# Routing the second layer's experts in two halves, and another order for the quantised layer's norms

## The chip, the cores and the metric

The kernel runs on one core of one Trainium2 chip. The metric is the device time of one execution in microseconds (us). Three runs of the kernel before gave 511.44, 512.49 and 512.89 us, so the median is 512.49 us.

## What is computed

Eight sub-layers follow one another on 8 batches of 256 tokens with 128 channels in float32. Each adds its result to x and normalises the sum ("LN" below). The reference, cut to its frame and to the two sub-layers that the change touches most:

```python
x = _layernorm(x + L0_attn(x)); x = _layernorm(x + L0_ffn(x))
x = _layernorm(x + L1_attn(x)); x = _layernorm(x + L1_ffn(x))   # L1_ffn: experts
x = _layernorm(x + L2_attn(x)); x = _layernorm(x + L2_ffn(x))   # L2_ffn: quantised
x = _layernorm(x + L3_attn(x)); x = _layernorm(x + L3_ffn(x))

# L1_ffn, 8 experts, 2 per token, capacity 80 per batch and expert
probs = softmax(x @ gate_w.T);  expert_mask = one_hot(top_k(probs, 2))
count = cumsum(expert_mask, axis=1)                  # place in the expert's queue
combine = (probs * kept)[..., None] * one_hot(place)
dispatch = (combine != 0)
d = einsum('bsm,bsec->ebcm', x, dispatch)            # gather
y = einsum('ebcm,bsec->bsm', (silu(d @ w1) * (d @ w3)) @ w2, combine)

# L2_ffn
xn = (x - mu) * rsqrt(var + 1e-3) * ln_gamma + ln_beta
w_q = clip(round(weight / (mean|weight| + EPS)), -1, 1)
gamma = max(|xn|)                                    # over all of xn
y = (clip(xn * 128 / gamma, ...) @ w_q) * (gamma * beta / 128)
```

## The kernel before, in words

All of x stays on chip as `x_tok`: 16 tiles of 128 tokens, in 4 chunks `c` of 4 tiles (2 batches each). Each engine has one program in a fixed, hand-written order; semaphores (`wait_ge`, `then_inc`) are all that joins them. No scheduler moves anything: an instruction starts when those ahead of it on its engine have started and its semaphores have come. The layers are numbered 0 to 7; layer 2 is L1_attn, 3 the experts, 4 L2_attn, 5 the quantised layer, 6 L3_attn, 7 L3_ffn.

One LN runs over three engines, chunk by chunk. VectorE (DVE) adds the layer's result in PSUM to x and takes mean and variance (`ln_stats`, lines 1113, 1115, 1118). GpSimd (POOL) makes `rstd = (var + eps)^-0.5` and `nmr = -mean*rstd` in four small instructions (`normaliser`, lines 569 to 572). Then the tiles are scaled, by VectorE (line 1123, which takes the mean and `rstd` and not `nmr`) or, in the layers of `BURST`, mostly by ScalarE (ACT, line 753, which takes `nmr`). TensorE (PE) transposes the chunk (`x_transpose`, line 1543) and ScalarE copies it out as `xT` (line 748).

Layer 2 is a loop over the 8 batches on PE: `gram_keys` (1703), `head_products` (1713), every second batch `sum_heads` (1695), and after the loop `heads_out` for the 4 chunks (1730). During the loop VectorE adds up 64 terms of layer 4's kernel (`kernel_terms`, 1218), two instructions each. Then come LN 2, the router (1754), a chain of 15 small VectorE instructions that picks the top two experts for all 16 tiles (1239 to 1254), the counts on PE (1778 to 1780), and for each tile a 0/1 dispatch matrix on VectorE (`dispatch`, 1267) and the combine weights on POOL (635). PE gathers the tokens of a batch (1794) and transposes its two combine tiles (`comb_transpose`, 1804). Both matrices have rings of 4 tiles. Between the first and the second gather stands `ssm_spectrum` (1743, 1746), which transforms layer 4's kernel; its result is copied out by ScalarE (875). Line 1847 starts the experts. `keep_clock` (1735) is matmuls whose result nobody reads.

Layer 5 needs two norms of the same statistics: `rstd2`, `nmr2` (POOL, 668 to 671), which make `xh` (DVE `bit_norm` for chunks 0 and 1, ACT `bit_apply` for 2 and 3), and layer 4's own LN (POOL 673, 674; DVE `ln_apply(4, c)`). The transposed `xh` is copied out (`xnT_out`, 926), its largest magnitude is found (`bit_max` 1327, 1361, then PE 1949, DVE 1363, PE 1952, DVE 1367), and the quantised product follows (1371, 1959, 1097).

The end of layer 6 and the start of layer 7: `add_d(7)` (1462) makes the last gated y, POOL multiplies it (718), PE transposes it (`y_transpose`, 2061), ACT copies it out and `out3(3)` (2074) is the last product of layer 6; `key(0)` (2149, 2150) and `receptance` (2158, 2160) are layer 7's first products.

## Time and profile before

| | us |
|---|---|
| median of three runs | 512.49 |
| the profiled execution, its own time | 513.3 |
| its span in the profile | 511.6 |
| PE busy | 457.4 (89%) |
| DVE busy | 314.8 (62%) |
| ACT busy | 208.3 (41%) |
| POOL busy | 207.5 (41%) |

Matmuls are pipelined, so a busy PE may also be a PE at a low clock or one whose matmuls overlap; the waits and the chain of work tell more than the share. The trace's times are microseconds from the start of the span. Between the span and the execution's own time lie 1.7 us that no record shows. In that execution the mean granted clock of TensorE was 0.986 of full speed: it was at the upper of its two levels (2.4 GHz) nearly everywhere, and at the lower one (1.2 GHz) in two places, around 365 to 371 us and around 481 to 484 us.

### The profile page before, as it was taken

How to read it: one execution, taken by the hardware profiler on the slowest of the kernel's cores; microseconds unless marked ns; L12 is line 12 of the kernel's file. 1: busy time of each engine (PE TensorE's matmuls, PEld its weight loads, DVE VectorE, ACT ScalarE, POOL GpSimd, SP SyncE). 2: the span in 40 equal slices, each digit the busy share in tenths (PEclk: the TensorE clock that was granted, in tenths of full speed). 3: DMA queues.
4: the chain of work that ended last, by engine and by line, in shares of the span. 5: the costliest groups of instructions: out<-in, count | busy, mean ns of one | idle time of the engine just before them, and what ended most of it. 6: DMA issues, size and time to landing. Idle time of an engine off the chain costs nothing.

```text
span 511.6 us, 7370 instructions
## 1 busy us (share of the span) xinstructions
PE 457.4 (89%) x2543; PEld 323.7 (63%) x2543; DVE 314.8 (62%) x850; ACT 208.3 (41%) x411; POOL 207.5 (41%) x264
## 2 busy tenths in 40 slices
PE   4878899899989899999999999989589989999793
PEld 2547578667765676666666679658256646666672
DVE  1687717199665794333333314697686979977485
ACT  1334633694341256333333222102334963563335
POOL 2596598000050697000000003596441326885424
PEclk9999999999999999999999999999799999999898
DMA  5930000400000000222222000000000000000002
GB/s 120 284 79 1 1 1 1 119 2 2 0 1 0 1 1 1 56 64 59 59 60 59 3 0 1 2 0 2 0 1 0 1 1 0 1 2 1 1 1 83
DMA packets 24813, 13.71 MB, mean 27 GB/s; under 512 B 7100, under 2 KB 24392, under 8 KB 24776
## 3 DMA queue, kind: packets, MB, share of 16 engines
q1 hardware_dynamic: 24776, 13.24, 9.8%
q8 instruction: 21, 0.34, 0.3%
q14 instruction: 16, 0.13, 0.1%
HBM read 12.18 MB, written 1.05 MB: 26 GB/s over the span
## 4 chain that ended last, share of the span: by engine, by line
PE 61%; DVE 16%; POOL 8%; issue 6%; ACT 5%; DMA 2%; SPq 1%; POOLq 0%; ACTq 0%; DVEq 0%
PE ps L1847 6%; PE ps L1817 5%; PE ps L1851 4%; PE ps L1876 4%; PE ps L1695 3%; DVE arena_b L1385 3%; PE ps L1656 3%; PE ps L1649 3%; PE ps L1713 3%; PE ps L1703 3%; PE ps L1794 2%; PE ps L1543 2%; DVE arena_a L1314 2%; PE ps L2041 2%; PE ps L1571 2%
## 5 line engine op out<-in xcount | busy, mean ns | idle before, releaser
L569 POOL TENSOR_SCALAR nmr<-mv 128x4 f32<-128x4 f32 x28 | 6.8, 242 | 199.9 <-DVE mv L1118 198.9
L1294 DVE TENSOR_TENSOR arena_a<-ps,arena_b 128x320 f32<-128x320 f32 (+1 forms) x64 | 31.4, 491 | 64.4 <-PE ps L1851 53.3
L897 ACT ACTIVATE arena_b<-ps 128x320 f32<-128x320 f32 (+1 forms) x64 | 27.9, 436 | 59.0 <-PE ps L1847 58.8
L1847 PE MATMUL ps<-arena_b,arena_a 128*128 128x320 f32 x128 | 46.1, 443 | 2.2 <-DVE arena_a L1294 1.0
L1113 DVE TENSOR_TENSOR x_tok<-ps,x_tok 128x512 f32<-128x512 f32 x20 | 13.6, 680 | 41.9 <-PE ps L1876 20.1
L1123 DVE TENSOR_SCALAR x_tok<-x_tok,mv,rstd 128x128 f32<-128x128 f32 x92 | 29.0, 378 | 16.4 <-POOL nmr L572 15.5
L635 POOL TENSOR_TENSOR arena_a<-arena_a 128x640 f32<-128x640 f32 x16 | 27.4, 1747 | 17.1 <-DVE arena_a L1267 12.5
L1851 PE MATMUL ps<-arena_b,arena_a 128*128 128x320 f32 x96 | 33.7, 432 | 0.0
L1847 PEld LDWEIGHTS ps<-arena_b,arena_a 128*128 128x128 f32 x128 | 22.8, 189 | 16.6 <-issue 7.0
L1218 DVE SCALAR_TENSOR_TENSOR arena_a<-arena_a 128x128 f32<-128x128 f32 x126 | 33.2, 340 | 0.0
L571 POOL TENSOR_TENSOR rstd<-rstd,mhalf 128x4 f32<-128x4 f32 x28 | 30.3, 1084 | 2.3
L1735 PE MATMUL ps<-wT,ident 128*128 128x512 f32 x58 | 29.4, 629 | 0.0
L1115 DVE BATCH_NORM_STATS2 bn<-x_tok 128x6 f32<-128x128 f32 x128 | 27.9, 281 | 1.1
L1817 PE MATMUL ps<-arena_a 128*128 128x320 f32 x96 | 27.2, 433 | 0.6 <-DVE arena_a L1294 0.6
L748 ACT ACTIVATE xT<-ps 128x512 f32<-128x512 f32 x24 | 14.2, 594 | 25.1 <-PE ps L1543 25.1
L683 POOL TENSOR_TENSOR arena_a<-tri,arena_b 128x1024 f32<-128x1024 f32 x8 | 17.9, 2236 | 15.0 <-DVE arena_b L1421 15.0
L1543 PEld LDWEIGHTS ps<-ident,x_tok 128*128 128x128 f32 x112 | 14.3, 151 | 15.1 <-issue 7.0
L1817 PEld LDWEIGHTS ps<-arena_a 128*128 128x128 f32 x96 | 18.2, 190 | 8.5 <-DVE arena_a L1294 1.1
L1267 DVE TENSOR_TENSOR arena_a<-iota_slot,arena_a 128x640 f32<-128x640 f32 x16 | 23.4, 1510 | 0.0
L1543 PE MATMUL ps<-ident,x_tok 128*128 128x128 f32 x112 | 18.5, 293 | 5.3 <-ACT x_tok L753 3.4
L1851 PEld LDWEIGHTS ps<-arena_b,arena_a 128*128 128x128 f32 x96 | 18.2, 190 | 7.6
L753 ACT ACTIVATE x_tok<-x_tok,nmr,rstd 128x128 f32<-128x128 f32 x36 | 14.9, 483 | 17.2 <-POOL nmr L572 17.2
(289 smaller groups left out, 1082.2 us busy)
## 6 DMA issues: line engine op xcount, KB each, us to landing
arena_a<-in_L_ffn_w SPq DMA_DIRECT2D x16, 192.0 KB, 2.7
arena_a<-in_L_ffn_w SPq DMA_DIRECT2D x8, 224.0 KB, 2.4
x_tok<-in_L_attn_x SPq DMA_DIRECT2D x4, 256.0 KB, 7.4
arena_a<-in_L_ffn_w SPq DMA_DIRECT2D x32, 32.0 KB, 2.4
out<-x_tok SPq DMA_DIRECT2D x4, 256.0 KB, 2.3
arena_a<-in_L_ffn_w SPq DMA_DIRECT2D x2, 256.0 KB, 6.9
arena_a<-in_L_attn_W_q SPq DMA_DIRECT2D x1, 512.0 KB, 5.2
arena_a<-in_L_attn_W_k SPq DMA_DIRECT2D x1, 512.0 KB, 6.8
```

The costliest lines, as they stand in the source:

```text
L571: link(g.tensor_tensor(scale[:, t], scale[:, t], mhalf[:, t], ALU.pow))
L635: g.tensor_tensor(comb[:, t % 4].rearrange("p (e s) -> p e s", s=CAP), disp[:, t % 4], r_pr[:, t, :].unsqueeze(2).broadcast_to([P, EXPERTS ...
L897: a.activation(esil[dst, n % 2, :], ps[src, 4 + n % 2, 0:HALF_SLOTS], ACT.Silu).then_inc(s_sil, 1)
L1115: ins = v.bn_stats(bn[:, i, :], x_tok[:, i, :])
L1123: ins = v.tensor_scalar(dst[:, i, :], x_tok[:, i, :], stats[:, i, 0:1], scale[:, i:i + 1], ALU.subtract, ALU.mult)
L1218: ins = v.scalar_tensor_tensor(out=kT[:, i], in0=kexp[:, q, :], scalar=kW[:, i, q:q + 1], in1=kT[:, i], op0=ALU.mult, op1=ALU.add)
L1294: v.tensor_tensor(eh[r, e % 2, j, HALF_SLOTS * hb:HALF_SLOTS * (hb + 1)], ps[r, (6 if full else 4) + m % 2, 0:HALF_SLOTS], esil[r, m % 2, ...
L1543: mm = te.transpose(ps[:, c, P * i:P * (i + 1)], src[:, CT * c + i, :], ident[:])
L1735: te.matmul(ps[:, bank, :], ident[:], wT[:, 0:BANK], start=True, stop=True)
L1817: te.matmul(ps[:, 2 * (e % 2) + hb, 0:HALF_SLOTS], ew2[e % 2][:, j, :], eh[:, e % 2, j, HALF_SLOTS * hb:HALF_SLOTS * (hb + 1)], start=(j = ...
L1847: te.matmul(ps[:, 4 + n % 2, 0:HALF_SLOTS], ew13[e % 2][:, at:at + P], rhs, start=True, stop=True).then_inc(s_eh1, 1)
L1851: te.matmul(ps[:, 6 + n % 2, 0:HALF_SLOTS], ew13[e % 2][:, at:at + P], rhs, start=True, stop=True).then_inc(s_eh3, 1)
```

## The change

Five things are done; the lines named are those of the kernel before.

1. The router works in two halves of 8 tiles (batches 0 to 3 and 4 to 7). `heads_out(0)` and `(1)`, the LN, the transposes and the router of chunks 0 and 1 move into layer 2's loop over batches. VectorE takes `ln_stats(2, 0)` after 28 of the 64 kernel terms, `ln_stats(2, 1)` after 45, and the first half's top two after 60; the last 4 terms come after the dispatch of tiles 0 to 3. Each instruction of the top-two chain has 64 elements instead of 128, and there are two chains.
2. The gathering is reordered: `gather(0)` before chunks 2 and 3 are fully routed, then `comb_transpose(0)`, `ssm_spectrum`, `gather(1)`, `comb_transpose(1)`, and only then the counts of the second half. ScalarE now copies all gathered tokens out (before, VectorE copied half of them, line 1279). Of the 14 `keep_clock` matmuls between LN 2 and the third gather 10 stay, in other places.
3. `ln_rstd` on POOL does `rstd` first and signals it at once; `nmr` is made only where ScalarE scales.
4. In layer 5, POOL makes all four `rstd2` and `nmr2` before layer 4's own `rstd`, and ScalarE instead of VectorE scales layer 4's `x_tok`, after `xnT_out(3)`. One `keep_clock` matmul goes.
5. `ln_apply(6, 1)` moves behind `add_d(7)` on VectorE, and on PE `key(0)` moves ahead of `y_transpose(7)` and `x_transpose(7, 1)`.

The diff, cut to its core (bank numbers, the second form of the semaphore counts and the bodies of the router's helpers, which are the old chain over half the tiles, are left out):

```diff
@@ -575,7 +594,18 @@
                 pool.wait_ge(s_mv, NC * layer + c + 1)
                 if layer:
                     pool.wait_ge(s_xtok, normalised(layer - 1, c))
-                normaliser(mv, rstd, nmr, c, 1e-5).then_inc(s_rstd, 1)
+                t = slice(CT * c, CT * (c + 1))
+                both = by_scalar_engine(layer, c)
+                link(g.tensor_scalar(rstd[:, t], mv[:, t, 1], 1e-5, None, ALU.add))
+                if both:
+                    g.tensor_scalar(nmr[:, t], mv[:, t, 0], -1.0, None, ALU.mult)
+                power = g.tensor_tensor(rstd[:, t], rstd[:, t], mhalf[:, t], ALU.pow)
+                if both:
+                    power.then_inc(s_rstd, 1)
+                    pool.wait_ge(s_rstd, rstd_at(layer, c) + 1)
+                    g.tensor_tensor(nmr[:, t], nmr[:, t], rstd[:, t], ALU.mult).then_inc(s_rstd, 1)
+                else:
+                    power.then_inc(s_rstd, 2)
...
@@ -669,9 +699,8 @@
                 link(g.tensor_scalar(rstd2[:, t], mv[:, t, 1], 1.0 + 1e-3, 1e-3 * 1e-5, ALU.mult, ALU.add))
                 link(g.tensor_tensor(rstd2[:, t], rstd2[:, t], mhalf[:, t], ALU.pow))
                 g.tensor_tensor(nmr2[:, t], nmr2[:, t], rstd2[:, t], ALU.mult).then_inc(s_rstd2, 1)
-                pool.wait_ge(s_xtok, normalised(3, c))
-                link(g.tensor_scalar(rstd[:, t], mv[:, t, 1], 1e-5, None, ALU.add))
-                g.tensor_tensor(rstd[:, t], rstd[:, t], mhalf[:, t], ALU.pow).then_inc(s_rstd, 1)
+            for c in range(NC):
+                ln_rstd(4, c)
             for c in range(NC):
                 ln_rstd(5, c)
...
+                if b == 5:
+                    xT_out(3, 0)
+                if b == 7:
+                    xT_out(3, 1)
                 head_products_out(b)
                 if 1 <= b + 1 < NC:
                     kernel_exp(b + 1)
+                if b == 4:
+                    ln_apply(2, 0)
+                if b == 6:
+                    ln_apply(2, 1)
                 if b >= 2 and b % 2 == 0:
                     l1M_out(b // 2 - 1)
+            router_exp(0)
             l1M_out(NC - 1)
-            for c in range(NC):
-                ln_apply(2, c)
-                if c:
-                    xT_out(3, c - 1)
-            xT_out(3, NC - 1)
-
-            act.wait_ge(s_lsub, 1)
-            a.activation(r_pr, r_lg, ACT.Exp).then_inc(s_lexp, 1)
+            ln_apply(2, 2)
+            ln_apply(2, 3)
+            xT_out(3, 2)
+            xT_out(3, 3)
...
@@ -932,6 +982,13 @@
             bit_apply(3)
             xnT_out(2)
             xnT_out(3)
+            for c in range(NC):
+                act.wait_ge(s_rstd, rstd_at(4, c) + 2)
+                act.wait_ge(s_xh, 2 * (c + 1))
+                for i in range(CT * c, CT * (c + 1)):
+                    ins = a.activation(x_tok[:, i, :], x_tok[:, i, :], ACT.Identity, bias=nmr[:, i:i + 1],
+                                       scale=rstd[:, i:i + 1])
+                ins.then_inc(s_xtok, 2)
             def z_out(c):
...
+            for q in range(28):
+                kernel_terms(q)
+            ln_stats(2, 0)
+            for q in range(28, 45):
+                kernel_terms(q)
+            ln_stats(2, 1)
+            for q in range(45, 60):
+                kernel_terms(q)
+            router_max(0)
+            top_two(0)
+            ln_stats(2, 2)
+            ln_stats(2, 3)
+            positions(0)
+            dispatch(0)
+            dispatch(1)
+            dve.wait_ge(s_rstd, rstd_at(2, NC - 1) + 1)
+            normalise(x_tok, mv, rstd, (NT - 2, NT - 1)).then_inc(s_xtok, 1)
+            dispatch(2)
+            dispatch(3)
+            for q in range(60, NSTATE):
+                kernel_terms(q)
+            dve.wait_ge(s_kacc, 2 * NSTATE)
+            v.tensor_scalar(kT[:, 0, 0:1], kT[:, 0, 0:1], cols[:, 18:19], None, ALU.add).then_inc(s_kacc, 1)
+            router_max(1)
             dve.wait_ge(s_kps, 1)
             v.tensor_copy(ktok, ps[:, 7, 0:2 * P].rearrange("p (i c) -> p i c", c=P)).then_inc(s_kt, 1)
-            for b in range(BATCH):
-                dve.wait_ge(s_xdp, 2 * b + 2)
-                v.tensor_copy(xd[:, 4:8, b, :], ps[:, 5 + 2 * (b % 2), 0:HALF_SLOTS].rearrange("p (e s) -> p e s", s=CAP)
-                              ).then_inc(s_xdv, 1)
-                if b + 2 < BATCH:
-                    dispatch(2 * b + 4)
-                    dispatch(2 * b + 5)
+            top_two(1)
+            positions(1)
+            for t in range(4, NT):
+                dispatch(t)
...
@@ -1346,23 +1425,17 @@
             ln_stats(4, 1, 2 * NC + 2)
             bit_norm(0)
             bit_norm(1)
-            ln_apply(4, 0)
-            ln_apply(4, 1)
             ln_stats(4, 2, 2 * NC + 3)
             ln_stats(4, 3, 2 * NC + 4)
             bit_max(0)
             bit_max(1)
             dve.wait_ge(s_rstd2, NC)
             normalise(xh, mv, rstd2, (NT - 2, NT - 1)).then_inc(s_xh, 1)
-            dve.wait_ge(s_xh, 6)
-            ln_apply(4, 2)
             bit_max(2)
             link(bit_max(3))
             v.tensor_reduce(cols[:, 29:30], cols[:, 25:29], AX.X, ALU.max).then_inc(s_gmx, 1)
             dve.wait_ge(s_gt, 1)
             v.tensor_reduce(cols[0:1, 36:37], ps[0:1, 4, 0:P], AX.X, ALU.max).then_inc(s_gm1, 1)
-            dve.wait_ge(s_xh, 2 * NC)
-            ln_apply(4, 3)
             dve.wait_ge(s_gb2, 1)
             v.tensor_scalar(most, ps[:, 5, 0:1], QCLIP / 128.0, None, ALU.mult)
             link(v.tensor_scalar(least, ps[:, 5, 0:1], -QCLIP / 128.0, None, ALU.mult))
...
@@ -1490,12 +1563,11 @@
                     if b + 1 < BATCH:
                         xs_out(b + 1)
                         scores_out(b + 1)
-                    if b == 7:
-                        ln_apply(6, 1)
                 if p < 8:
                     tap3(p)
 
             add_d(BATCH - 1)
+            ln_apply(6, 1)
             ln_stats(6, 2)
             mean_square(3)
             square_k(0)
...
+            gram_keys(0)
+            for b in range(BATCH):
+                if b + 1 < BATCH:
+                    gram_keys(b + 1)
+                if b == 3:
+                    heads_out(0)
+                if b == 5:
+                    x_transpose(3, 0)
+                    heads_out(1)
+                head_products(b)
+                if b == 5:
+                    router(0)
+                if b >= 2 and b % 2 == 0:
+                    sum_heads(b // 2 - 1)
+                if b == 6:
+                    x_transpose(3, 1)
+            router(1)
+            sum_heads(BATCH // GB - 1)
+            heads_out(2)
+            heads_out(3)
             keep_clock(1)
-            x_transpose(3, 1)
-            keep_clock(1)
-            router(0)
-            x_transpose(3, 2)
-            keep_clock(1)
-            x_transpose(3, 3)
-            router(1)
-            router(2)
-            router(3)
-            pe.wait_ge(s_kacc, 2 * NSTATE + 1)
-            pe.wait_ge(s_t1, BATCH * 2)
-            te.transpose(ps[:, 7, 0:P], kT[:, 0], ident[:])
-            te.transpose(ps[:, 7, P:2 * P], kT[:, 1], ident[:]).then_inc(s_kps, 1)
-            keep_clock(6)
-            pe.wait_ge(s_mask, 1)
-            mpair = r_mask.rearrange("p (b two) e -> p b two e", two=2)
-            te.matmul(ps[:, 5, 0:64], tri[:], mpair[:, :, 0, :], start=True, stop=True)
-            te.matmul(ps[:, 5, 64:128], tri[:], mpair[:, :, 1, :], start=True, stop=False)
-            te.matmul(ps[:, 5, 64:128], ones[:], mpair[:, :, 0, :], start=False, stop=True).then_inc(s_cnt, 1)
-            keep_clock(3)
-            pe.wait_ge(s_pos, 1)
-
+            counts(0)
+            keep_clock(5)
...
+            x_transpose(3, 2)
+            gather(0)
+            x_transpose(3, 3)
+            router(2)
+            router(3)
+            pe.wait_ge(s_kacc, 2 * NSTATE + 1)
+            te.transpose(ps[:, 7, 0:P], kT[:, 0], ident[:])
+            te.transpose(ps[:, 7, P:2 * P], kT[:, 1], ident[:]).then_inc(s_kps, 1)
+            comb_transpose(0)
+            ssm_spectrum()
+            pe.wait_ge(s_kf, 1)
+            gather(1)
+            comb_transpose(1)
+            pe.wait_ge(s_xda, 1)
+            keep_clock(2, 4)
+            counts(1)
+            keep_clock(2, 4)
+            gather(2)
+            for b in range(3, BATCH):
                 gather(b)
-                if b:
-                    comb_transpose(b - 1)
+                comb_transpose(b - 1)
...
@@ -2172,11 +2257,11 @@
 
             pe.wait_ge(s_mv, 6 * NC + 2)
             x_transpose(7, 0)
-            y_transpose(BATCH - 1)
-            x_transpose(7, 1)
             pe.wait_ge(s_pad, 1)
             pe.wait_ge(s_wmix, 2)
             key(0)
+            y_transpose(BATCH - 1)
+            x_transpose(7, 1)
             out3(3)
             receptance(0)
             key(1)
```

First place, PE between the router and the third gather, with the semaphores that each row waits for. Before, the counts (L1778 to L1780) stand ahead of the first gather (L1794):

```order
L1773 MATMUL ps<-ident,arena_a 128x128 [waits l1_head_products_ready,ssm_kernel_terms_added]
L1774 MATMUL ps<-ident,arena_a 128x128
L1735 MATMUL ps<-wT,ident 128x512 x6
L1778 MATMUL ps<-arena_a,tri 128x64 [waits moe_top2_mask_ready]
L1779 MATMUL ps<-arena_a,tri 128x64
L1780 MATMUL ps<-arena_a,ones 128x64
L1735 MATMUL ps<-wT,ident 128x512 x3
L1794 MATMUL ps<-arena_a,x_tok 128x320 [waits moe_dispatch_ready,moe_positions_ready]
L1794 MATMUL ps<-arena_a,x_tok 128x320 x3
```

In the changed kernel the second half's counts are L1826 to L1828, the gather is L1862, `comb_transpose` L1876, `keep_clock` L1634 and the spectrum L1806 and L1809:

```order
L1809 MATMUL ps<-arena_b 128x128 x2
L1862 MATMUL ps<-arena_a,x_tok 128x320 [waits moe_dispatch_ready,ssm_spectrum_ready]
L1862 MATMUL ps<-arena_a,x_tok 128x320 x3
L1876 MATMUL ps<-ident,arena_a 128x128 [waits moe_combT_ready,moe_combine_weights_ready]
L1876 MATMUL ps<-ident,arena_a 128x128 x4
L1876 MATMUL ps<-ident,arena_a 128x128 [waits moe_combT_ready,moe_combine_weights_ready]
L1876 MATMUL ps<-ident,arena_a 128x128 x4
L1634 MATMUL ps<-wT,ident 128x512 [waits moe_xd_ready]
L1634 MATMUL ps<-wT,ident 128x512
L1826 MATMUL ps<-arena_a,tri 128x32 [waits moe_top2_mask_ready]
L1827 MATMUL ps<-arena_a,tri 128x32
L1828 MATMUL ps<-arena_a,ones 128x32
```

The counts of the second half have moved behind the spectrum, the second gather and four groups of transposes.

Second place, VectorE at the start of layer 5. Before, L1123 on `arena_a` is `bit_norm(1)`, on `x_tok` it is `ln_apply(4, 0)` and `(4, 1)`, and L1113 to L1118 are `ln_stats(4, 2)`:

```order
L1123 TENSOR_SCALAR arena_a<-x_tok,mv,arena_b 128x128 [waits bit_rstd_ready]
L1123 TENSOR_SCALAR arena_a<-x_tok,mv,arena_b 128x128 x3
L1123 TENSOR_SCALAR x_tok<-x_tok,mv,rstd 128x128 [waits rstd_ready]
L1123 TENSOR_SCALAR x_tok<-x_tok,mv,rstd 128x128 x3
L1123 TENSOR_SCALAR x_tok<-x_tok,mv,rstd 128x128 [waits rstd_ready]
L1123 TENSOR_SCALAR x_tok<-x_tok,mv,rstd 128x128 x3
L1113 TENSOR_TENSOR x_tok<-ps,x_tok 128x512 [waits layer_out_ready,bias_added_to_x]
L1115 BN_STATS bn<-x_tok 128x6 [waits dve_chain]
L1115 BN_STATS bn<-x_tok 128x6 x3
L1118 BN_AGGR mv<-bn 128x2 [waits dve_chain]
L1118 BN_AGGR mv<-bn 128x2 x3
```

Now, with L1180 for L1123 and L1170 to L1175 for L1113 to L1118:

```order
L1180 TENSOR_SCALAR arena_a<-x_tok,mv,arena_b 128x128 [waits bit_rstd_ready]
L1180 TENSOR_SCALAR arena_a<-x_tok,mv,arena_b 128x128 x3
L1170 TENSOR_TENSOR x_tok<-ps,x_tok 128x512 [waits layer_out_ready,bias_added_to_x]
L1172 BN_STATS bn<-x_tok 128x6 [waits dve_chain]
L1172 BN_STATS bn<-x_tok 128x6 x3
L1175 BN_AGGR mv<-bn 128x2 [waits dve_chain]
L1175 BN_AGGR mv<-bn 128x2 x3
L1170 TENSOR_TENSOR x_tok<-ps,x_tok 128x512 [waits layer_out_ready,bias_added_to_x]
```

The eight instructions of `ln_apply(4, 0)` and `(4, 1)` are gone from between `bit_norm(1)` and `ln_stats(4, 2)`.

Third place, PE between layers 6 and 7. Before, L2074 is `out3`, L1543 `x_transpose`, L2061 `y_transpose(7)`, L2149 and L2150 `key(0)`:

```order
L2074 MATMUL ps<-wT,arena_b 128x128 x7
L1543 MATMUL ps<-ident,x_tok 128x128 [waits x_tok_normalised,mean_var_ready]
L1543 MATMUL ps<-ident,x_tok 128x128 x3
L2061 MATMUL ps<-ident,arena_b 128x128 [waits ssd_yT_ready,ssd_gated_y_ready]
L2061 MATMUL ps<-ident,arena_b 128x128 x3
L1543 MATMUL ps<-ident,x_tok 128x128 [waits x_tok_normalised]
L1543 MATMUL ps<-ident,x_tok 128x128 x3
L2149 MATMUL ps<-arena_a,wnow 128x512 [waits xT_ready,mix_weights_split,mix_padding_set]
L2150 MATMUL ps<-arena_a,wT 128x512
L2074 MATMUL ps<-wT,arena_b 128x128 [waits ssd_yT_ready]
```

Now, with L2159 for `out3`, L1615 for `x_transpose`, L2146 for `y_transpose(7)`, L2234 and L2235 for `key(0)`:

```order
L2159 MATMUL ps<-wT,arena_b 128x128 x7
L1615 MATMUL ps<-ident,x_tok 128x128 [waits x_tok_normalised,mean_var_ready]
L1615 MATMUL ps<-ident,x_tok 128x128 x3
L2234 MATMUL ps<-arena_a,wnow 128x512 [waits xT_ready,mix_weights_split,mix_padding_set]
L2235 MATMUL ps<-arena_a,wT 128x512
L2146 MATMUL ps<-ident,arena_b 128x128 [waits ssd_yT_ready,ssd_gated_y_ready]
L2146 MATMUL ps<-ident,arena_b 128x128 x3
L1615 MATMUL ps<-ident,x_tok 128x128 [waits x_tok_normalised]
L1615 MATMUL ps<-ident,x_tok 128x128 x3
L2159 MATMUL ps<-wT,arena_b 128x128 [waits ssd_yT_ready]
```

`key(0)` has moved from behind both transposes to ahead of them.

## Rows read from the trace of the kernel before

**Rows 1.** The chain of work that ended last, by engine.

```profile
PE 61%; DVE 16%; POOL 8%; issue 6%; ACT 5%; DMA 2%; SPq 1%; POOLq 0%; ACTq 0%; DVEq 0%
```

**Rows 2.** Windows: stretch, length, PE, PEld, DVE, ACT, POOL busy, clock, DMA.

```profile
364.30:371.30 7.00, 5.36 (x12) 2.72 (x13) 3.11 (x9) 2.35 (x5) 2.93 (x6) 0.51 0.00 0
480.00:484.20 4.20, 4.20 (x13) 2.32 (x12) 0.85 (x7) 1.75 (x6) 2.70 (x5) 0.59 0.01 4
```

**Rows 3.** Timeline, layer 0's LN: start, duration, engine, line, operation.

```profile
46.63 0.23 POOL L570 TENSOR_SCALAR rstd<-mv 128x4 f32<-128x4 f32 x1
48.06 0.20 POOL L572 TENSOR_TENSOR nmr<-nmr,rstd 128x4 f32<-128x4 f32 x1
48.30 1.92 DVE L1123 TENSOR_SCALAR x_tok<-x_tok,mv,rstd 128x128 f32<-128x128 f32 x4 [1.32 <-POOL nmr L572]
```

**Rows 4.** Timeline, PE from the last `sum_heads` to the router.

```profile
138.42 3.72 PE L1695 MATMUL ps<-arena_b,arena_a 128*128 128x256 f32 x16 [0.70 <-ACT arena_b L832]
141.98 3.73 PE L1730 MATMUL ps<-arena_b,xT 128*128 128x128 f32 x32
152.18 0.95 PE L1754 MATMUL ps<-wT,xT 128*128 128x8 f32 x8
```

**Rows 5.** Timeline, DVE: kernel terms, ends of the top-two chain, last dispatches.

```profile
125.88 9.85 DVE L1218 SCALAR_TENSOR_TENSOR arena_a<-arena_a 128x128 f32<-128x128 f32 x37
158.53 0.29 DVE L1239 TENSOR_REDUCE arena_a<-arena_a 128x16 f32<-128x128 f32 x1 [0.37 <-ACT arena_a L861]
163.03 0.29 DVE L1254 TENSOR_TENSOR arena_a<-arena_a 128x128 f32<-128x128 f32 x1
190.87 3.27 DVE L1267 TENSOR_TENSOR arena_a<-iota_slot,arena_a 128x640 f32<-128x640 f32 x2
```

**Rows 6.** Dispatch and combine lines: count, shortest/median/longest ns, starts.

```profile
L1267 DVE TENSOR_TENSOR arena_a<-iota_slot,arena_a x16: 815/1672/1877, 164.7 to 192.3; 128x640 f32<-128x640 f32 x16
L635 POOL TENSOR_TENSOR arena_a<-arena_a x16: 1252/1832/1835, 165.6 to 196.4; 128x640 f32<-128x640 f32 x16
```

**Rows 7.** Timeline, PE and ACT from the spectrum to the experts.

```profile
170.23 0.49 PE L1743 MATMUL ps<-arena_b 128*128 128x128 f32 x2 [1.19 <-DVE arena_b L1276]
173.21 1.02 ACT L875 ACTIVATE arena_b<-ps 128x1024 f32<-128x1024 f32 x1 [4.77 <-PE ps L1746]
177.64 2.32 PE L1794 MATMUL ps<-arena_a,x_tok 128*128 128x320 f32 x8
197.54 0.70 PE L1847 MATMUL ps<-arena_b,arena_a 128*128 128x320 f32 x2
```

**Rows 8.** Timeline, layer 5 from `bit_norm(1)` to `ln_stats(5, 0)`.

```profile
355.61 1.12 DVE L1123 TENSOR_SCALAR arena_a<-x_tok,mv,arena_b 128x128 f32<-128x128 f32 x4 [2.39 <-POOL arena_b L671]
362.68 1.65 ACT L753 ACTIVATE arena_a<-x_tok,arena_b 128x128 f32<-128x128 f32 x4 [4.44 <-POOL arena_b L671]
366.08 0.88 ACT L753 ACTIVATE arena_a<-x_tok,arena_b 128x128 f32<-128x128 f32 x2 [1.75 <-POOL arena_b L671]
369.70 0.16 DVE L1361 TENSOR_REDUCE cols<-cols 128x1 f32<-128x4 f32 x1
371.32 0.27 PE L1949 MATMUL ps<-ident,cols 128*1 128x128 f32 x1
374.96 0.75 DVE L1097 SCALAR_TENSOR_TENSOR x_tok<-ps,cols,x_tok 128x512 f32<-128x512 f32 x1
```

**Rows 9.** Timeline, the end of layer 6 and the start of layer 7.

```profile
476.69 1.11 DVE L1123 TENSOR_SCALAR x_tok<-x_tok,mv,rstd 128x128 f32<-128x128 f32 x4 [2.85 <-POOL nmr L572]
478.48 1.26 POOL L718 TENSOR_TENSOR arena_b<-arena_b,arena_a 128x512 f32<-128x512 f32 x1 [1.83 <-DVE arena_b L1462]
479.80 0.66 PE L2061 MATMUL ps<-ident,arena_b 128*128 128x128 f32 x4 [2.46 <-POOL arena_b L718]
480.90 1.91 PE L2149 MATMUL ps<-arena_a,wnow 128*128 128x512 f32 x2
484.13 1.95 PE L2074 MATMUL ps<-wT,arena_b 128*128 128x128 f32 x16
```

173 lines of the change are left out of this document (97 added, 76 removed).

## The prediction

> **What bounds the kernel now.** I read the chain of waits first, then the windows, then the timeline around each place that the change touches. The chain is 61% PE, 16% DVE, 8% POOL and 5% ACT [rows 1]: PE sets the time, and where it doesn't, a norm or a small DVE or POOL step between two PE stretches does. Such joints are what the change edits. The windows show what a joint can cost beyond its wait: PE's clock is at 0.51 (the lower level, 1.2 GHz) from 364.3 to 371.3, while PE counts as busy 5.36 of 7.00 us, and at 0.59 from 480.0 to 484.2 [rows 2]. The reader should see in each timeline row the bracket: it names who let the instruction go, and so whether the change moves that one.
>
> **Part 1, POOL's order in `ln_rstd`.** In layer 0 the scaling at 48.30 waits for L572, which starts at 48.06 and takes 0.20, though VectorE doesn't need `nmr` [rows 3]. L572 and its gap go (48.30 - 48.06 = 0.24), and the instruction that stands ahead of L570 now stands behind it or is left out (another 0.30 of issue and work; L570 takes 0.23). About -0.6. LN 1 and 3 lie beside PE work (0). In LN 5 chunk 3 is scaled by VectorE; -0.2. LN 7 is scaled by ScalarE, which still needs `nmr`: 0. Bounds: 0 to -1.
>
> **Part 2, the router in halves.** From the last `sum_heads` (138.42, after an idle 0.70) PE reaches the end of `heads_out` at 141.98 + 3.73 = 145.7 [rows 4]. Into the loop go half of `heads_out`, which is only moved, and new there: two transposes (0.66 each, as `y_transpose`, which has the same form [rows 9]) and the routers of two chunks (0.95 for 8 instructions [rows 4]). That is 2.3; `router(1)` fills the 0.70, so the last `heads_out` ends about 1.6 later, at 147.3. For chunks 2 and 3 the LN therefore starts later too.
>
> VectorE's queue then decides. The first top-two chain is over before 147. `ln_stats(2, 2)` and `(2, 3)` end near 151, `positions(0)` and two dispatches near 152.8, the two scaled tiles near 153.4. A dispatch takes 0.82 alone, up to 1.88 beside POOL, whose combine takes 1.25 alone and 1.83 beside VectorE [rows 6]. The two engines alternate: a pair costs 3.27 / 2 + the step between starts, near 1.8. Two dispatches and the last eight kernel-term instructions (9.85 / 37 = 0.27 each [rows 5]) meet four combines of POOL, 4 x 1.83 = 7.3. If the terms wait as the dispatches do, the last term ends at 153.4 + 7.3 = about 161; if they don't, at 159.4. I take 161, since dispatches are seen to wait.
>
> The Trainium skill ("SBUF — State Buffer", section "Who interferes with whom") has the two engines share a port pair under an exclusive lock. By it the terms, with two inputs in SBUF, wait, as I assume; the other price (159.4) would be 1.6 less.
>
> From there: copy and transposes of the kernel to about 163, `comb_transpose(0)` beside ScalarE's copies, the spectrum from 163.6, which from its start to ScalarE's copy takes 173.21 - 170.23 = 3.0, the copy 1.0, `gather(1)` 2.3 [rows 7]: 169.5 to 170. Then `comb_transpose(1)` must wait for ScalarE, now the only one to copy tokens out: 171.7. `keep_clock` twice (1.2 to 1.7) and `counts(1)` with `positions(1)` (1.3) put dispatch 4 at 174.7. The second top-two chain (15 instructions in 163.32 - 158.53 = 4.8 for 128 elements [rows 5], some 4 for 64) runs beside this and costs nothing. Twelve dispatches are left, nine pairs and the start: 3.35 + 9 x 1.79 = 19.5, so the last ends at 194.2. Before it ended at 190.87 + 3.27 = 194.1 [rows 5]. That is the point of this part: before, only ten dispatches followed the spectrum; now twelve follow it, and what was won in the first half is spent again.
>
> On top stands a new idle time of PE. After `gather(0)`, at about 158, PE has nothing until the kernel is added up at 161 and then works in pieces until 163.6. The low clock near 480 began after PE had idled for 2.46 [rows 9]; the one near 365 where ACT had waited 4.44 for POOL, and PE for ACT [rows 8]. If the clock falls, the cost is half the PE work done under it: the stretch of 4.2 us at 0.59 costs 4.2 x 0.41 = 1.7 [rows 2]; if it stays low through spectrum, copy, gather and transposes, some 7.7 us more. Bounds of this part: -1.5 (terms free, clock kept) to +7.7. I take +1.5, nearest to the row of the short stretch.
>
> The Trainium skill ("TensorE: Matmul & The Clock Gate", section "Part 1: The HAM clock gate") says that "the default state is throttled, and activity releases the throttle". That speaks against this part: `keep_clock(5)` now stands ahead of the gap instead of in it. The two windows above agree.
>
> **Parts 3 and 4, layer 5.** Four releases move, and each is late by another row. `bit_norm(1)` at 355.61 waited 2.39 for POOL [rows 8], where `rstd` of chunk 0 (1.5, L570 and a pow) stood ahead of `rstd2(1)`: now about 354.1. The 8 tiles of `ln_apply(4, 0)` and `(4, 1)` are gone from VectorE (1.12 per four, overlapped 1.0: 2.1), so `ln_stats(4, 2)` is earlier by 3.5. `bit_apply(2)` at 362.68 waited 4.44 for POOL and comes 3.5 earlier; the tiles of chunk 3 at 366.08, which waited 1.75, 4.9 earlier, since one more `rstd` is gone ahead of them. The maximum at 369.70 comes at about 364.3, bounded then by ScalarE's copies of the transposed tiles and VectorE's `bit_max`. PE's 1949 at 371.32 stood behind slow `keep_clock` matmuls (1.6 after the maximum); now about 0.3 after it, 364.6: -6.7. The rest of that chain is as before, so the first result, at 374.96, comes near 368.2 [rows 8].
>
> What replaces it: ScalarE scales 16 tiles (1.65 / 4 = 0.41 each [rows 8], 6.6 in all), after `xnT_out(3)`. Chunk by chunk these end near 366, 368, 370 and 371 at the latest, where `ln_stats(5, c)` wants them at 368, 370, 372 and 374. They are hidden, by 1 to 3 us. If POOL's four `rstd` come later, all of the gain above 4 goes first. The clock may again fall here, at 359 to 364, and then costs up to 2.4. Bounds: -6.8 to -3.5. Value -6.3.
>
> **Part 5, layer 6 to 7.** `ln_apply(6, 1)` at 476.69 waited 2.85 for POOL, and `add_d(7)` stood behind it; POOL's product started at 478.48, released by it [rows 9]. Now `add_d(7)` doesn't wait: the product is bounded by POOL itself, which has two short instructions of the norm to end, near 476.15. PE waited 2.46 until 479.80 for that product. Now `key(0)` stands in this wait: its first two matmuls took 1.91 and all of it 484.13 - 480.90 = 3.2, at the low clock [rows 2, 9]; started at about 478.0 at the upper one it takes half, 1.7. Both transposes follow, and `out3(3)` comes at 481.0 in place of 484.13. -3.1; I take -3.0. Bounds -3.5 to -1.4 (if the clock is low all the same). Moving `ln_apply(6, 1)` later delays `x_transpose(7, 1)`, which now stands behind `key(0)` anyway.
>
> **Sum.** -0.6 + 1.5 - 6.3 - 0.2 - 3.0 = -8.6. The profiled execution took 513.3, so 504.7; it was 0.8 above the median of 512.49, hence 503.9.
>
> **Rivals.**
> A. The halves pay. For it: the second half's dispatches need only `counts(1)`, and if the terms don't contend and the clock is kept, part 2 gives -1.5 or a little more in place of +1.5. Against: dispatches beside POOL are at 1.67 in the median and not at 0.82 [rows 6]. 513.3 - 11.6 - 0.8 = 500.9.
> B. The clock falls in both gaps, for a spell each. Part 2 then costs 4, layer 5 gives 4.4, the rest 3.8: -4.2, so 508.3. For it: both low stretches of before came after such gaps [rows 2]. Against: the gap near 161 has a `kps` transpose and `comb_transpose(0)` in it.
> C, the other side: PE's clock falls at 158 and stays low until the experts, because each gather waits some 3 us for its pair of dispatches. The eight-matmul gather, 2.32 at the upper clock [rows 7], would take about 4.6, and from the point where gather and transposes outlast a pair of dispatches (3.6) PE becomes the bound: 7.7 + 6 x 2.9 = 25 for part 2, less 10 elsewhere: 527. It decides from 10 us on. Against: before, the same rhythm kept the upper clock.
> D. Part 2 costs about 10 and eats the rest (ScalarE's single queue for tokens and combine tiles becomes the bound): about 512.5, no change.
>
> **How the numbers follow.** Forecast 0.62, A 0.13, B 0.18, C 0.04, D 0.03. A measurement of this kernel tells differences over 0.3%, 1.5 us, from none. Faster: 0.62 + 0.13 + 0.18 = 0.93; same 0.03; slower 0.04. The range goes from A's 500.9, rounded out to 500.5, to B's 508.3, rounded to 508.5; what lies beyond is C, D and the outer halves of A and B, some 0.2.
>
> **What would show it.** Dispatch 4 at 173 to 176 less 0.6, and the experts' first matmul within 2 of 197.54 [rows 7]; a PE idle time of about 3 near 160, and the granted clock behind it. From the end of layer 4 to `ln_stats(5, 0)` 6 to 7 less, with x_tok's scaling never named as releaser of `ln_stats(5, c)`. `out3(3)` 3 earlier against its surroundings, and no clock below 0.9 near 480. Wrong would be: experts that start over 3 earlier or later, or layer 5 with a wait of VectorE for ScalarE's `x_tok`.

## The result and the profile after

The changed kernel takes 506.31 us (median of four runs, 506.07 to 506.64), against 512.69 us for the kernel before in the same series. The ratio is 0.987, with a 95% interval of 0.984 to 0.991. In a second series it was 0.986 (0.982 to 0.990). So it is 6.4 us faster. The forecast was 503.9, in a range of 500.5 to 508.5. The profiled execution took 506.5, its span is 504.7. That is 6.9 less than the span of before, where the forecast's own sum was 8.6.

The parts below are numbered as in the prediction: part 1 is item 3 of the change (`ln_rstd`), part 2 items 1 and 2 (the halves and the gathering), parts 3 and 4 item 4 (layer 5), part 5 item 5 (the tail).

The span can be cut at instructions that stand in both kernels. The third number is the difference, the fourth the forecast's term.

| stretch | before | changed | difference | forecast |
|---|---|---|---|---|
| start to PE's wait of 0.83 in layer 2's loop | 102.33 | 101.71 | -0.62 | -0.6 |
| to the experts' first matmul | 95.21 | 99.51 | +4.30 | +1.5 |
| to `ln_stats(4, 0)` | 150.55 | 150.53 | -0.02 | 0 |
| to layer 5's first result | 26.87 | 19.81 | -7.06 | -6.3 |
| to PE's last wait for VectorE in layer 6's loop | 98.60 | 98.04 | -0.56 | -0.2 |
| to `out3(3)` | 10.57 | 7.63 | -2.94 | -3.0 |
| to the end | 27.47 | 27.47 | 0 | 0 |

The cuts that no other row shows, before and then changed (start, duration, engine, line, operation; in brackets the wait ahead and who ended it):

```profile
102.33 1.99 PE L1703 MATMUL ps<-arena_b 128*128 128x512 f32 x4 [0.83 <-ACT arena_b L824]
348.09 0.68 DVE L1113 TENSOR_TENSOR x_tok<-ps,x_tok 128x512 f32<-128x512 f32 x1
473.56 1.10 PE L2131 MATMUL ps<-arena_b 128*128 128x64 f32 x8 [0.46 <-DVE arena_b L1477]
```

```profile
101.71 1.98 PE L1780 MATMUL ps<-arena_b 128*128 128x512 f32 x4 [0.83 <-ACT arena_b L853]
351.75 0.68 DVE L1170 TENSOR_TENSOR x_tok<-ps,x_tok 128x512 f32<-128x512 f32 x1
469.60 1.10 PE L2216 MATMUL ps<-arena_b 128*128 128x64 f32 x8 [0.27 <-DVE arena_b L1550]
```

One term is off by more than 1 us, the second. The rest of this section shows each place in the changed kernel's trace. First the chain of work that ended last, which answers to [rows 1]:

```profile
PE 62%; DVE 18%; ACT 6%; POOL 6%; issue 5%; DMA 1%; SPq 1%; DVEq 0%; ACTq 0%; POOLq 0%
```

POOL's share fell from 8% to 6%: its norms are the edited part. In layer 0, VectorE's timeline answers to [rows 3]:

```profile
47.64 1.95 DVE L1180 TENSOR_SCALAR x_tok<-x_tok,mv,rstd 128x128 f32<-128x128 f32 x4 [0.83 <-POOL rstd L602]
```

The releaser is now the line that makes `rstd`, and the wait is 0.83 instead of 1.32. The scaling starts 0.66 earlier, of which 0.16 was there before the norm began. From the last step of the statistics to the scaling it is 1.94 in each of the twelve profiled executions with part 1 and 2.44 in the two without it, so part 1 is worth 0.50 here. The other 0.12 of the table's first difference is chance: that stretch alone varies by 2 us between executions.

In the gathering, PE's timeline from the router to the experts (a float32 matmul leaves two records, so x8 is four matmuls):

```profile
155.67 1.91 PE L1817 MATMUL ps<-wT,xT 128*128 128x8 f32 x16
161.24 0.48 PE L1904 MATMUL ps<-ident,arena_a 128*128 128x128 f32 x1 [3.66 <-DVE arena_a L1355]
161.72 1.27 PE L1876 MATMUL ps<-ident,arena_a 128*128 128x128 f32 x5
163.88 1.30 PE L1876 MATMUL ps<-ident,arena_a 128*128 128x128 f32 x5 [0.89 <-ACT arena_b L906]
164.97 0.64 PE L1806 MATMUL ps<-arena_b 128*128 128x128 f32 x2
171.10 2.42 PE L1862 MATMUL ps<-arena_a,x_tok 128*128 128x320 f32 x8 [1.11 <-ACT arena_b L920]
175.58 1.88 PE L1634 MATMUL ps<-wT,ident 128*128 128x512 f32 x4
177.30 0.30 PE L1826 MATMUL ps<-arena_a,tri 128*128 128x32 f32 x2
201.22 0.73 PE L1932 MATMUL ps<-arena_b,arena_a 128*128 128x320 f32 x2
```

VectorE in the same place:

```profile
156.76 4.18 DVE L1275 SCALAR_TENSOR_TENSOR arena_a<-arena_a 128x128 f32<-128x128 f32 x8
165.87 0.23 DVE L1315 TENSOR_TENSOR arena_a<-arena_a 128x64 f32<-128x64 f32 x1
178.16 0.23 DVE L1322 TENSOR_TENSOR arena_a<-ps,arena_a 128x64 f32<-128x64 f32 x1 [12.06 <-PE ps L1828]
178.30 19.51 DVE L1329 TENSOR_TENSOR arena_a<-iota_slot,arena_a 128x640 f32<-128x640 f32 x12
```

ScalarE's copy of the spectrum:

```profile
170.03 1.02 ACT L920 ACTIVATE arena_b<-ps 128x1024 f32<-128x1024 f32 x1 [4.11 <-PE ps L1809]
```

And two windows (stretch, length, PE, PEld, DVE, ACT and POOL busy, granted clock, DMA):

```profile
161.00:170.00 9.00, 7.87 (x36) 7.31 (x36) 4.19 (x19) 1.66 (x3) 0.00 (x0) 0.53 0.00 1
360.00:370.00 10.00, 7.08 (x26) 3.08 (x24) 6.58 (x26) 8.36 (x18) 8.10 (x19) 1.00 0.00 0
```

PE idles 3.66. The granted clock falls to the lower level while it idles, near 159.3, and PE works at that level from 161.24 to about 169.5; over 161 to 170 the mean is 0.53 of full speed. The spectrum, from its start to ScalarE's copy at 170.03, takes 5.06; before it took 3.0 [rows 7]. The second thing to see is VectorE's 12.06 of idle time. The second half's mask was ready at 166.1 and nothing was done with it until PE's counts came, which start at 177.3. From there twelve dispatches take 19.51, and the experts follow. In layer 5 the clock is now 1.00, where it was 0.51 [rows 2]. There the engines' timelines answer to [rows 8]; VectorE:

```profile
357.66 1.11 DVE L1180 TENSOR_SCALAR arena_a<-x_tok,mv,arena_b 128x128 f32<-128x128 f32 x4 [0.77 <-POOL arena_b L701]
358.69 0.68 DVE L1170 TENSOR_TENSOR x_tok<-ps,x_tok 128x512 f32<-128x512 f32 x1
367.75 0.16 DVE L1436 TENSOR_REDUCE cols<-cols 128x1 f32<-128x4 f32 x1
371.56 0.75 DVE L1154 SCALAR_TENSOR_TENSOR x_tok<-ps,cols,x_tok 128x512 f32<-128x512 f32 x1
```

ScalarE and PE in the same place:

```profile
362.69 1.65 ACT L782 ACTIVATE arena_a<-x_tok,arena_b 128x128 f32<-128x128 f32 x4 [1.30 <-POOL arena_b L701]
364.59 0.88 ACT L782 ACTIVATE arena_a<-x_tok,arena_b 128x128 f32<-128x128 f32 x2 [0.25 <-POOL arena_b L701]
366.90 3.26 ACT L989 ACTIVATE x_tok<-x_tok,nmr,rstd 128x128 f32<-128x128 f32 x8
373.01 1.65 ACT L989 ACTIVATE x_tok<-x_tok,nmr,rstd 128x128 f32<-128x128 f32 x4 [0.57 <-POOL nmr L606]
```

```profile
364.39 0.66 PE L1615 MATMUL ps<-ident,arena_a 128*128 128x128 f32 x4 [1.53 <-ACT arena_a L782]
367.96 0.27 PE L2034 MATMUL ps<-ident,cols 128*1 128x128 f32 x1 [0.92 <-DVE cols L1436]
```

All of this stands 3.66 late because of the gathering (351.75 - 348.09; that PE's idle time there is 3.66 too is a coincidence). With that taken off, `bit_norm(1)` is 1.6 earlier than in [rows 8], `bit_apply(2)` 3.65, chunk 3's tiles 5.15, the maximum 5.6 and PE's transpose of it 7.0. ScalarE's scaling of chunk 3 ends at 374.66. The last `ln_stats(5, c)` begins at 377.46 (VectorE, L1154), so the scaling is covered by 2.8, but POOL's `nmr` and not ScalarE sets its last two chunks.

At the end of layer 6, PE's timeline answers to [rows 9], and POOL's row is the product that `y_transpose(7)` needs:

```profile
474.15 1.10 PE L2234 MATMUL ps<-arena_a,wnow 128*128 128x512 f32 x2 [0.78 <-ACT arena_a L1100]
475.94 0.60 PE L2146 MATMUL ps<-ident,arena_b 128*128 128x128 f32 x4
477.23 2.05 PE L2159 MATMUL ps<-wT,arena_b 128*128 128x128 f32 x16 [0.25 <-ACT arena_b L1070]
```

```profile
472.03 1.27 POOL L747 TENSOR_TENSOR arena_b<-arena_b,arena_a 128x512 f32<-128x512 f32 x1
```

The wait of 2.46 is gone. The product is done at 473.30, before `key(0)` has begun, and the transpose that needs it stands behind `key(0)` until 475.94.

### The profile page after: what moved, and what is told of

It is laid out like the page before. It is cut to its first block, busy times and chain, and to the rows that moved or that the text cites. A ratio compares the mean times of both kernels' runs of the same rounds, so it can differ in the third digit from the quotient of the medians.

```text
span 504.7 us, 7367 instructions
## 1 busy us (share of the span) xinstructions
PE 454.3 (90%) x2539; PEld 324.4 (64%) x2539; DVE 313.3 (62%) x844; ACT 216.2 (43%) x428; POOL 200.3 (40%) x236
## 4 chain that ended last, share of the span: by engine, by line
PE 62%; DVE 18%; ACT 6%; POOL 6%; issue 5%; DMA 1%; SPq 1%; DVEq 0%; ACTq 0%; POOLq 0%
PE ps L1932 7%; PE ps L1889 5%; PE ps L1936 5%; PE ps L1961 4%; PE ps L1862 3%; DVE arena_b L1458 3%; PE ps L1733 3%; PE ps L1726 3%; PE ps L1790 3%; PE ps L1780 3%; PE ps L1772 2%; DVE arena_a L1329 2%; DVE arena_a L1393 2%; PE ps L1615 2%; PE ps L2126 2%
## 5 line engine op out<-in xcount | busy, mean ns | idle before, releaser
L599 POOL TENSOR_SCALAR rstd<-mv 128x4 f32<-128x4 f32 x32 | 7.8, 244 | 197.1 <-DVE mv L1175 196.4
L1170 DVE TENSOR_TENSOR x_tok<-ps,x_tok 128x512 f32<-128x512 f32 x20 | 13.7, 683 | 37.5 <-PE ps L1961 20.1
L602 POOL TENSOR_TENSOR rstd<-rstd,mhalf 128x4 f32<-128x4 f32 x32 | 35.2, 1100 | 2.7
L1275 DVE SCALAR_TENSOR_TENSOR arena_a<-arena_a 128x128 f32<-128x128 f32 x126 | 35.4, 361 | 0.0
L665 POOL TENSOR_TENSOR arena_a<-arena_a 128x640 f32<-128x640 f32 x16 | 25.4, 1610 | 21.8 <-DVE arena_a L1329 20.8
L1180 DVE TENSOR_SCALAR x_tok<-x_tok,mv,rstd 128x128 f32<-128x128 f32 x76 | 25.2, 394 | 9.5 <-POOL rstd L602 8.8
L1634 PE MATMUL ps<-wT,ident 128*128 128x512 f32 x48 | 23.3, 600 | 0.0
L1615 PEld LDWEIGHTS ps<-ident,x_tok 128*128 128x128 f32 x112 | 14.3, 149 | 11.9 <-issue 5.8
L1862 PE MATMUL ps<-arena_a,x_tok 128*128 128x320 f32 x64 | 19.3, 444 | 2.7 <-DVE arena_a L1329 1.2
L1615 PE MATMUL ps<-ident,x_tok 128*128 128x128 f32 x112 | 18.0, 287 | 3.0 <-ACT x_tok L782 1.4
```

The source lines that it names most:

```text
L602: power = g.tensor_tensor(rstd[:, t], rstd[:, t], mhalf[:, t], ALU.pow)
L665: g.tensor_tensor(comb[:, t % 4].rearrange("p (e s) -> p e s", s=CAP), disp[:, t % 4], r_pr[:, t, :].unsqueeze(2).broadcast_to([P, EXPERTS ...
L1275: ins = v.scalar_tensor_tensor(out=kT[:, i], in0=kexp[:, q, :], scalar=kW[:, i, q:q + 1], in1=kT[:, i], op0=ALU.mult, op1=ALU.add)
L1615: mm = te.transpose(ps[:, c, P * i:P * (i + 1)], src[:, CT * c + i, :], ident[:])
L1862: mm = te.matmul(ps[:, 4 + 2 * (b % 2) + h, 0:HALF_SLOTS], x_tok[:, t, :], disp[:, t % 4, 4 * h:4 * h + 4, :], start=(k == 0), stop=(k == 1))
```

## The experiments

The start of the kernel, before any edited line but one, varies by about 2 us between executions (PE's wait in layer 2's loop began between 101.2 and 103.2). Medians of a few runs therefore blur differences of 1 us, and the stretches of the table above tell more. Both are given. Ratios are to the kernel before, run on the same chip in the same series. In these series the kernel before took 513.8 to 514.1, about 1.2 more than beside the first run of the changed kernel. Expectations in microseconds that start from 506.3 or 512.5 are to be read with that: halves_alone, no_halves and kc_in_gap came out 0.5 to 0.9 above their ranges, which is less than that.

The stretch to the experts has a scatter of its own. Up to there the changed kernel, changed_again, key_back, apply_back, rstd_between and tail_back are one program, and it took 99.51, 99.16, 99.16, 98.48, 98.81 and 98.35. In the first three the lower clock lasted some 10 us, from 159.5 to 169.8 or the like, in the last three some 7. Differences from 99.51 in this stretch are therefore up to 1.2 too large.

**Part 2 alone, and all but part 2.** The first kernel is the kernel before with the second part's edits; the second is the changed kernel with the router and the gathering of before. Both diffs are against the changed kernel and cut to a few lines:

```diff
 # halves_alone: parts 1, 3, 4 and 5 as before
-            for c in range(NC):
-                ln_rstd(4, c)
+                pool.wait_ge(s_xtok, normalised(3, c))
+                link(g.tensor_scalar(rstd[:, t], mv[:, t, 1], 1e-5, None, ALU.add))
...
 # no_halves: parts 1, 3, 4 and 5 kept, the router in one piece
-            router_max(0)
-            top_two(0)
+            layer_norm(2)
...
```

> The kernel before with part 2 alone (router and gathering in two halves), everything else as before. Changed against before, the experts started 3.7 later, and 0.65 had been won in layer 0, so part 2 cost 4.3 us there. If that cost belongs to part 2 by itself, this kernel takes 512.5 + 4.3 = 516.8 (516.0 to 517.6). If it comes from something else (the other parts changed how POOL and VectorE meet in layer 2), it takes 512.5 to 514.

> The changed kernel without part 2: router and gathering as before, parts 1, 3, 4 and 5 kept. The parts add up if they are independent: 506.3 - 4.3 = 502.0 (501.3 to 502.8). If layer 5 or the tail gained only because of what part 2 did ahead of them, it takes 504 or more.

halves_alone took 518.15, ratio 1.007 (1.005 to 1.010), so it is slower than before, by some 4 us. Its stretch to the experts is 99.44, +4.23 against before. no_halves took 503.66, ratio 0.979 (0.976 to 0.982), some 3 us better than the changed kernel. The parts add up, and part 2 by itself is a loss. In no_halves the stretch to the experts was 96.00 and not 95.21, since the clock fell in the router of that execution (0.68 from 155 to 160), where before it had not.

**The gap filled.** Four `keep_clock` matmuls stand in PE's idle 3.66:

```diff
             router(3)
+            keep_clock(4)
             pe.wait_ge(s_kacc, 2 * NSTATE + 1)
```

> The changed kernel with four more keep_clock matmuls in PE's idle 3.66 us ahead of the kernel's transposes (they take about 3.5, bank 6, read by nobody). Theory C (the lower clock from 161 to 169 is what part 2 was mis-sized by): the spectrum takes 3.0 instead of 5.1, comb_transpose(0) is faster by 1, dispatch 4 starts 3.0 to 3.5 earlier and the kernel takes 503.1 (502.5 to 503.8). Theory O (the second half's dispatches are late because their counts stand behind gather and transposes that wait for ScalarE; the clock only stretches work inside waits): under 1 us, 505.3 to 506.3.

It took 504.43, ratio 0.980 (0.976 to 0.984). The stretch to the experts is 96.04 in place of 99.51: -3.47, as theory C has it; against the six executions of the unfilled program it is -2.3 to -3.5. PE and one window of this kernel:

```profile
158.87 3.68 PE L1634 MATMUL ps<-wT,ident 128*128 128x512 f32 x8
165.12 0.39 PE L1806 MATMUL ps<-arena_b 128*128 128x128 f32 x2
169.08 2.42 PE L1862 MATMUL ps<-arena_a,x_tok 128*128 128x320 f32 x8 [1.11 <-ACT arena_b L920]
```

```profile
161.00:170.00 9.00, 6.87 (x44) 5.07 (x43) 5.61 (x25) 2.69 (x4) 0.00 (x0) 1.00 0.01 3
```

The clock is 1.00 and the spectrum with its wait takes 3.96 from 165.12 to the second gather, instead of 6.13. The added matmuls compute nothing that is read, but they stand where PE had nothing to do. Over all runs the picture is the same: the clock fell in this gap in each of the nine profiled executions in which it was not filled, and in none of the three in which it was (kc_in_gap, gap_and_counts, all_three).

**The counts earlier.** The second half's counts go ahead of the second gather, and four `keep_clock` are left out:

```diff
             ssm_spectrum()
+            counts(1)
             pe.wait_ge(s_kf, 1)
             gather(1)
             comb_transpose(1)
-            pe.wait_ge(s_xda, 1)
-            keep_clock(2, 4)
-            counts(1)
-            keep_clock(2, 4)
```

> The changed kernel with counts(1) ahead of gather(1) instead of behind comb_transpose(1), and without the four keep_clock around it. The lower clock at 161 to 169 stays. Theory O: dispatch 4 starts near 171.2 instead of 178.3, gather(2) near 176.5 instead of 179.9; the ring of four tiles still holds dispatch 8 back until gather(2) is done, so the last gather starts near 193.2 instead of 197.9: 506.3 - 4.7 = 501.6 (500.8 to 502.8). Theory C alone: POOL's and VectorE's twelve pairs set the pace whatever their start, or the clock falls again without keep_clock: 505 or more.

It took 497.93, ratio 0.968 (0.964 to 0.972). The stretch to the experts is 91.91: -7.60, well over the -4.7 expected. VectorE in this kernel:

```profile
169.94 1.56 DVE L1329 TENSOR_TENSOR arena_a<-iota_slot,arena_a 128x640 f32<-128x640 f32 x2
172.73 2.52 DVE L1329 TENSOR_TENSOR arena_a<-iota_slot,arena_a 128x640 f32<-128x640 f32 x2 [1.23 <-issue]
182.51 2.97 DVE L1329 TENSOR_TENSOR arena_a<-iota_slot,arena_a 128x640 f32<-128x640 f32 x2 [0.63 <-PE ps L1862]
```

The first two dispatches take 0.78 each, without POOL beside them. Six batches then follow without an idle time of PE. From the gather of batch 4 on one comes every 3.25, a gather and two transposed tiles, where the changed kernel needed 3.59. A dispatch takes 0.99 in the median instead of 1.87, so VectorE and POOL no longer take turns all the time; that it is because they have a lead of two tiles is read from the rows and was not tested by itself. The expectation kept the pace of 3.6 and so missed 2 to 3 us.

**The `keep_clock` around the counts.** The order stays as changed, the four matmuls go:

```diff
             comb_transpose(1)
             pe.wait_ge(s_xda, 1)
-            keep_clock(2, 4)
             counts(1)
-            keep_clock(2, 4)
```

> The changed kernel without the four keep_clock around counts(1), which stays behind comb_transpose(1). It splits what counts_early_nokc won (7.6). Dispatch 4 then starts 1.7 earlier (two keep_clock of 0.86 stood ahead of the counts), and all else in the gathering follows: 1.7 less, 504.8. If the keep_clock carried most of the 7.6: 4 or more less. If the clock falls without them: no gain or a loss.

It took 504.29, ratio 0.981 (0.979 to 0.984). The stretch is 96.96: -2.55. 1.7 of it are the two matmuls ahead of the counts; the other 0.8 was already there when the second gather began (68.57 behind the wait in layer 2's loop, for 69.39), since the lower clock lasted some 7 us in that execution and not 10. So of the 7.6 the filler carries 1.7, and 5.9 is left for the order. No run has the counts early and the filler kept, so the order's share is known by subtraction only. The clock did fall again without the filler, from 178.6 to 181.7, but beside VectorE's dispatches it cost nothing that the stretch shows. PE and a window:

```profile
177.51 6.27 PE L1862 MATMUL ps<-arena_a,x_tok 128*128 128x320 f32 x16 [1.85 <-DVE arena_a L1329]
```

```profile
180.00:185.00 5.00, 5.00 (x22) 3.51 (x22) 4.44 (x4) 1.89 (x4) 4.49 (x4) 0.84 0.00 0
```

**Both.** Gap filled and counts early:

```diff
             router(3)
+            keep_clock(4)
...
             ssm_spectrum()
+            counts(1)
             pe.wait_ge(s_kf, 1)
             gather(1)
             comb_transpose(1)
-            pe.wait_ge(s_xda, 1)
-            keep_clock(2, 4)
-            counts(1)
-            keep_clock(2, 4)
```

> The changed kernel with both edits: four keep_clock in the gap ahead of the kernel's transposes, counts(1) ahead of gather(1), no keep_clock behind comb_transpose(1). Alone they took 3.5 and 7.6 from the stretch between the first gather and the experts (48.1). If they are independent (clock: spectrum and transposes at the upper clock; order: dispatch 4 starts when the spectrum ends), 11: the stretch is 37 and the kernel takes 495.5 (494.5 to 496.5). If PE's and VectorE's own rhythm in the gathering bounds from then on, the clock's share is lost and it takes what the counts alone took, 498.

> The changed kernel once more, as the measure for the three beside it on the same chip. Ratio to before 0.987 again, if chips and sessions only shift both kernels alike.

It took 497.02, ratio 0.967 (0.962 to 0.972). The changed kernel beside it took 506.55. The stretch to the experts is 88.80, -10.71: the two gains add up, short of 0.4. The median is 0.5 above the expected range, and layer 5 is a reason. There this execution took 20.66 instead of 19.81, with the same wait of 1.53 on PE and the same program. The clock had fallen, as it had in kc_in_gap. A window of gap_and_counts:

```profile
355.00:360.00 5.00, 4.24 (x12) 1.25 (x10) 2.10 (x6) 4.92 (x12) 4.43 (x11) 0.66 0.00 0
```

**POOL's order in layer 5.** `rstd` and `nmr` of layer 4 go between the chunks' `rstd2`. Before, `rstd` stood there and `nmr` was not made, so this order is a little longer than that of before:

```diff
                 g.tensor_tensor(nmr2[:, t], nmr2[:, t], rstd2[:, t], ALU.mult).then_inc(s_rstd2, 1)
-            for c in range(NC):
                 ln_rstd(4, c)
```

> The changed kernel with layer 4's rstd and nmr (1.9 per chunk) back between the rstd2 of chunks on POOL; ScalarE still scales x_tok. Theory P (POOL's order gives about half of layer 5's 7.1): bit_norm(1) 1.9 later, and chunk 3's rstd2 1.9 later once more: 3.8 slower than the changed kernel. Theory V (it is VectorE's being rid of 16 scalings): under 1 slower.

It took 511.39, 4.8 more than the changed kernel beside it, ratio 0.995 (0.993 to 0.998). Layer 5's stretch is 24.76 against 19.81: +4.95. Theory P holds, with about 1 more from the clock. VectorE in this kernel:

```profile
359.41 1.12 DVE L1179 TENSOR_SCALAR arena_a<-x_tok,mv,arena_b 128x128 f32<-128x128 f32 x4 [2.80 <-POOL arena_b L701]
376.23 0.75 DVE L1153 SCALAR_TENSOR_TENSOR x_tok<-ps,cols,x_tok 128x512 f32<-128x512 f32 x1
```

The wait is 2.80 for 0.77. The stretch is still 2.1 shorter than before (26.87 - 24.76). Of that, 1.24 is there at the maximum (it comes 20.37 behind `ln_stats(4, 0)`, where it came 21.61 behind it before), which VectorE reaches without the scalings; the rest lies behind the maximum, where one `keep_clock` matmul is gone. So some 2 of the 7.1 belong to what parts 3 and 4 do beside POOL's order, and most of the other 5 to the order of four small instructions on an engine that is 40% busy. The order of before has two instructions in place of four between the chunks and would have cost about 0.4 less at `bit_norm(1)`.

**The tail.** Each of part 5's two moves back, and both:

```diff
 # key_back
-            key(0)
             y_transpose(BATCH - 1)
             x_transpose(7, 1)
+            key(0)
             out3(3)
 # apply_back
+                    if b == 7:
+                        ln_apply(6, 1)
...
             add_d(BATCH - 1)
-            ln_apply(6, 1)
```

> The changed kernel with key(0) back behind y_transpose(7) and x_transpose(7, 1). In the changed kernel POOL's product ends at 473.3, while y_transpose waits until 475.9 behind key(0). Theory T1 (with ln_apply(6, 1) out of the way the product is early, and key(0) need not fill anything): out3(3) comes 0 to 0.8 earlier, no change or 0.5 faster. Theory T2 (the prediction's: key(0) fills a wait that would bring the lower clock): 1.4 or more slower.

> The changed kernel with ln_apply(6, 1) back ahead of add_d(7) on VectorE, key(0) still ahead of y_transpose(7). The product of POOL then ends near 475.1 instead of 473.3, which y_transpose, at 475.9 behind key(0), doesn't notice. Theory T3 (either of the two moves is enough, since each takes the product off PE's path): within 0.5 of the changed kernel. Theory T4 (the move on VectorE carries the 2.9 alone): 2 or more slower.

> The changed kernel without part 5: both moves undone. Theory T3: 2.9 slower than the changed kernel, of it 1.4 a wait of PE for the product and 1.4 key(0) at the lower clock; a granted clock below 0.7 behind the wait. If the tail's gain was a matter of where the whole sequence stood in time and not of these two moves: under 1 slower.

| kernel | median, ratio | to `out3(3)` |
|---|---|---|
| changed | 506.55, 0.986 | 7.63 |
| key_back | 506.01, 0.984 (0.980 to 0.988) | 6.83 |
| apply_back | 505.84, 0.985 (0.982 to 0.988) | 7.63 |
| tail_back | 507.35, 0.987 (0.985 to 0.990) | 8.26 |

T1 holds against the prediction: with `key(0)` behind the transposes `out3(3)` is 0.8 earlier. T3 is right about the order: with `key(0)` ahead, VectorE's move changes nothing at all. It is wrong about the size: both moves together are worth 0.6, not 2.9, which is what the expectation gave to the other view, that the gain was a matter of where the sequence stood and not of the two moves. PE in tail_back, and in halves_alone, whose tail has part 1 undone as well:

```profile
475.20 0.66 PE L2147 MATMUL ps<-ident,arena_b 128*128 128x128 f32 x4 [1.84 <-POOL arena_b L747]
477.85 1.95 PE L2160 MATMUL ps<-wT,arena_b 128*128 128x128 f32 x16
```

```profile
484.12 0.98 PE L2136 MATMUL ps<-ident,arena_b 128*128 128x128 f32 x4 [2.48 <-POOL arena_b L737]
488.45 1.95 PE L2149 MATMUL ps<-wT,arena_b 128*128 128x128 f32 x16
```

In tail_back the wait is 1.84 and the clock stayed at 1.00. In halves_alone it is 2.48, as before, and the clock fell to 0.79 in the window from 482 to 486. So part 1 had shortened POOL's norm here by 0.6, and with the shorter wait the lower clock didn't come. Together that is 10.58 - 8.26 = 2.3 us, the larger part of the tail's 2.9: 0.6 of wait and 1.7 of clock. It is one execution of each, and the sequence also stands some 9 us earlier in tail_back. That the shorter wait kept the clock is likely and not proved; no run changes the wait alone.

**All that the runs point to.** gap_and_counts with `key(0)` back, and one more `keep_clock` in layer 5's wait:

```diff
-            keep_clock(3, 7)
+            keep_clock(4, 7)
             x_transpose(5, 2)
```

> The changed kernel with everything that the earlier runs point to: four keep_clock in the gap, counts(1) ahead of gather(1) without the keep_clock behind it, key(0) back behind the two transposes, and one more keep_clock in layer 5's wait ahead of the third transpose (PE idles 1.5 there, and in two of the runs the lower clock followed). Against the changed kernel -10.7 in the stretch to the experts and -0.8 in the tail; if the added keep_clock holds the clock in layer 5 its stretch is 19.8 (20.7 otherwise). 506.5 - 11.5 = 495.0 (494.0 to 496.5), ratio to before 0.964. If the gains run into each other, 497 as gap_and_counts.

It took 495.48 (493.97 to 497.13), ratio 0.964 (0.961 to 0.967): 11 us faster than the changed kernel and 18.6 faster than before. The stretches are 88.79, 19.82 in layer 5 and 6.82 to `out3(3)`, all as expected, at a mean clock of 0.995. That the added `keep_clock` holds the clock in layer 5 is supported and not shown: PE's wait there falls from 1.53 to 0.67, and the mean clock is 0.994 to 0.997 in all six runs, where it was 0.990 to 0.993 in four of the eight runs of kc_in_gap and gap_and_counts. But the same layer 5 without it also ran at 1.00 in five profiled executions, and the ratio isn't told apart from that of gap_and_counts.

## Why the prediction came out as it did

**Part 1, right where it was priced, and missed where it wasn't.** -0.6 expected in layer 0, and 0.50 measured. The table's -0.62 comes closer by chance. LN 5 gave -0.1 (9.87 to 9.75 from layer 5's first result to PE's wait for chunk 3) where -0.2 was said, and 0.35 came in layer 6's loop, where `nmr` is no longer made and PE's last wait for VectorE fell from 0.46 to 0.27. The sum counted layer 6 in part 5 only. There the same two instructions were worth 0.6 of wait, and likely 2.3 with the clock.

**Part 2, the mechanism right, the clock's term mis-sized.** The working had the twelve dispatches take 19.5, and they took 19.51. It had VectorE's kernel terms wait for POOL's combines: eight took 4.18, 0.52 each in place of 0.27 [rows 5]. The Trainium skill's rule ("SBUF — State Buffer", section "Who interferes with whom"), by which VectorE and GpSimd share a port pair under an exclusive lock, agrees with this trace. The working had PE idle about 3, and PE idled 3.66. What failed is the step "the cost is half the PE work done under it: the stretch of 4.2 us at 0.59 costs 1.7", and the choice of +1.5 by "the row of the short stretch". PE worked at the lower clock from 161.2 to about 169.5, about twice as long, and all of it lay on the path: copies, `comb_transpose(0)` and the spectrum follow each other. kc_in_gap took away 3.47 (2.3 against the shortest of the six executions of that program). What remains of part 2 without the clock is 4.30 - 3.47 = +0.8, where the working had 0. The bounds, -1.5 to +7.7, held it. The length of a low stretch had two instances in the rows, 4 and 7 us, and the sum took the shorter. Two of the prediction's own signs came out against it here: dispatch 4 started at 178.30 and not at 173 to 176 less 0.6, and the experts' first matmul came at 201.22, 3.7 later than before, which the prediction had named as a sign of being wrong. The forecast of the whole stayed in its range, and layer 5 and layer 6, which gave 1.1 more than said, hid part of the miss.

The Trainium skill's sentence ("TensorE: Matmul & The Clock Gate", section "Part 1: The HAM clock gate") that activity releases the throttle is borne out: matmuls that nobody reads, put into the gap, held the clock at 1.00.

**What the working saw and did not follow.** It said that "what was won in the first half is spent again", since twelve dispatches follow the spectrum. It took the place of `counts(1)` as given. The 12.06 of idle time on VectorE in the changed kernel is there in the working too, as the distance from a mask near 166 to dispatch 4 at 174.7. With the filler around the counts left out as well it was worth more than all else: 7.6, of which the order alone is some 5.9.

**Part 3 and 4, right.** Each release moved as the working said: `bit_norm(1)` 1.6 earlier (1.5), `ln_stats(4, 2)` 3.66 (3.5), `bit_apply(2)` 3.65 (3.5), chunk 3 5.15 (4.9), the maximum 5.6 (5.4), the transpose 7.0 (6.7). The working reached -6.8 and the sum took -6.3, with a clock that might fall. It didn't fall in the changed kernel's two profiled executions nor in three other kernels with the same layer 5, and did in four more, at 0.7 to 0.9 each. So -7.06 rather than -6.2 or so is in part luck. The cover for ScalarE's scaling, 1 to 3 in the working, was 2.8 at chunk 3.

**Part 5, the right number for partly wrong reasons.** -3.0 expected, -2.94 measured. The step "now `key(0)` stands in this wait" failed. With VectorE's move the product of POOL starts at 472.03, within 0.2 of the 476.15 of the working less the 4.0 by which all stands earlier. It ends at 473.3. But the working let `y_transpose(7)` follow `key(0)` without asking whether it could have gone first, and that costs 0.8. And the two moves share their gain: either one takes the wait away. With both undone only 0.6 is lost, so most of the 2.94 came with part 1 and the clock and not with part 5. That the number fits is luck.

**The rivals.** B named what happened in half: the clock fell in the first gap, where part 2 took 4.30 (4 was said), and not in layer 5. A failed with the clock and with dispatches that still take turns. C did not come about: the clock was back at 1.00 before the second gather. Nor did D.

Against the sum of -8.6, part 2 cost 2.8 more than said, and layer 5 gave 0.8 more and the stretch behind it 0.4 more: -6.9.

## What to carry to other kernels

When work is split in halves, look at what the second half waits for in program order. Here its mask was ready 11 us before the three small matmuls that used it. Moving them, and leaving out the filler around them, was worth 7.6, more than the whole change. Price a new idle time of PE by all the work that may follow it on the path at half clock, not by a short stretch seen elsewhere: here 8.2 us of such work cost 3.5. Where PE waited 3.66 anyway, four matmuls for nobody cost nothing. Two edits that shorten the same wait are to be priced once, and undone together before either is credited. A stretch that scatters by 1 us wants more than one execution before a difference is read to a tenth.

## What was not expected of the hardware

The same layer 5 with the same wait of PE (1.53) kept the clock at 1.00 in five profiled executions, and in four the clock fell (to 0.66 over 5 us in gap_and_counts). In no_halves it was kept behind a wait of 1.78. A wait doesn't decide it alone, and no run here tells what else does. Dispatches and combines that run in turns need 3.59 for the two tiles of a batch, and with a lead of two tiles the same work kept up with PE's 3.25.
